# Finer ordering of a graph's edges, and per-edge weights fetched by an indirect DMA, in a relational graph layer

**Trace summary.** How to read it: one execution, slowest core, us unless ns; L and a number is a source line. 1 busy time by engine, 2 the same in 40 slices (tenths; PEclk the granted TensorE clock), 3 DMA queues, 4 the chain that set the end, 5 groups by cost and what they waited for, 6 DMA issues and landing times. The chain is left out here.

```text
span 4405.0 us, 55711 instructions
## 1 busy us (share of the span) xinstructions
PE 3941.7 (89%) x21016; PEld 3543.5 (80%) x21016; DVE 1663.1 (38%) x3189; ACT 762.2 (17%) x1129; POOL 763.6 (17%) x689
## 2 busy tenths in 40 slices
PE   2999999999999999999999959999989572989746
PEld 2999999999899999999999945555569472877635
DVE  6000000000454545454545124444443577214353
ACT  3111112112111111111111101111111110122201
POOL 1888840000000000000000025555520000000000
PEclk9999999999999999999999979999999785989868
DMA  3344433332222222222222237777731022111212
GB/s 97 84 106 106 104 86 103 104 101 84 96 76 92 75 94 74 95 74 95 75 92 76 80 110 214 220 219 219 220 115 39 1 95 86 34 47 43 61 38 95
DMA packets 147805, 432.13 MB, mean 98 GB/s; under 512 B 24274, under 2 KB 31561, under 8 KB 147679
## 3 DMA queue, kind: packets, MB, share of 16 engines
q1 hardware_dynamic: 109599, 294.27, 20.6%
q0 software_dynamic: 38080, 136.33, 11.6%
HBM read 275.17 MB, written 155.01 MB: 98 GB/s over the span
## 5 line engine op out<-in xcount | busy, mean ns | idle before, releaser
L143 PE MATMUL psum<-r_wh,ath 128*125 128x384 f32 x4320 | 1487.7, 344 | 4.7 <-PEq L646 3.5
L144 PE MATMUL psum<-r_wl,ath 128*125 128x384 f32 x4320 | 1459.4, 338 | 0.0
L146 PE MATMUL psum<-r_wh,atl 128*125 128x384 f32 x4320 | 1108.3, 338 | 0.0
L143 PEld LDWEIGHTS psum<-r_wh,ath 128*125 128x125 f32 x4320 | 802.7, 186 | 14.5 <-PEq L646 3.7
L144 PEld LDWEIGHTS psum<-r_wl,ath 128*125 128x125 f32 x4320 | 801.2, 185 | 0.0
L146 PEld LDWEIGHTS psum<-r_wh,atl 128*125 128x125 f32 x4320 | 780.3, 186 | 0.1
L728 POOL DMA_INDIRECT yg<-scratch_y,records x344 | 338.3, 983 | 2288.9 <-POOLq L522 1973.0
L578 ACT ACTIVATE ys<-psum 125x768 f32<-125x768 f32 x360 | 291.2, 809 | 1864.9 <-PE psum L146 1848.0
L595 DVE TENSOR_TENSOR r_wl<-r_raw,r_wh 128x4608 fp32r<-128x4608 f32 x35 | 173.6, 4959 | 906.1 <-ACT r_wh L582 903.8
L769 PE MATMUL psum<-yg,g_sel 128*125 128x384 f32 x1376 | 493.7, 502 | 0.3 <-issue 0.3
L618 DVE TENSOR_TENSOR count<-count,psum 125x1284 f32 x180 | 268.3, 1491 | 570.4 <-PE psum L654 570.4
(11 more groups left out here) (341 smaller groups left out, 3289.1 us busy)
## 6 DMA issues: line engine op xcount, KB each, us to landing
scratch_y<-ys SPq DMA_DIRECT2D x360, 375.0 KB
r_raw<-in_L_gnn_W_rel SPq DMA_DIRECT2D x34, 2304.0 KB, 28.0
room<-scratch_y SPq DMA_DIRECT2D x2, 3750.0 KB
yg<-scratch_y,records POOLq DMA_INDIRECT x344, 4.5
scratch_table<-records POOLq DMA_INDIRECT x330, 4.8
xs<-in_x SPq DMA_DIRECT2D x5, 750.0 KB
room<-in_x SPq DMA_DIRECT2D x10, 375.0 KB
scratch_x<-room SPq DMA_DIRECT2D x10, 375.0 KB
```

The lines of the kernel that those rows point to most:

```text
L143: nc.tensor.matmul(o, lh, rh, start=start, stop=False)
L144: nc.tensor.matmul(o, lh, rl, start=False, stop=False)
L146: last = nc.tensor.matmul(o, ll, rh, start=False, stop=stop)
```

**Starting point.**

| | us |
|---|---|
| time, median of 3 runs (lowest, highest) | 4403.43 (4401.9, 4404.93) |
| profiled execution: its own time, its span | 4406.72, 4405.0 |
| order, normalisation and transposition, ahead of the relation stage | 0 to 89 |
| scatter of the records on GpSimd, first and last start | 88.9, 609.1 |
| window 88 to 605 (relation products, no counting): TensorE busy of 517 | 515.32 |
| window 605 to 1112 (relation products, no counting): TensorE busy of 507 | 505.24 |
| first and last start of a counting product | 1120.5, 2449.0 |
| window 1120 to 2449 (relation products with counting): TensorE busy of 1329 | 1328.52 |
| gather of rows on GpSimd, first and last start | 2583.2, 3236.5 |
| TensorE over the span: busy, share | 3941.7, 89% |

**Reference program.**

```python
seg = edge_type * n + dst
agg = segment_sum(x[src], seg, num_segments=N_REL * n)
cnt = segment_sum(ones, seg, num_segments=N_REL * n)
mean = agg.reshape(N_REL, n, -1) / maximum(cnt, 1.0).reshape(N_REL, n, 1)
h1 = einsum('rni,rio->no', mean, W_rel) + x @ W_root + b_rgcn
xw = h1 @ W_gcn
deg = segment_sum(ones, dst, num_segments=n) + 1.0
dinv = rsqrt(deg)
norm = dinv[src] * dinv[dst]
out = segment_sum(xw[src] * norm[:, None], dst, num_segments=n) + xw * (dinv * dinv)[:, None] + b_gcn
```

**Patch.** An edge's key becomes its destination tile and the third (417 nodes) of the source range that its source lies in: 30 keys in place of 10. Each block of 128 edges holds edges of one key, so its counts lie in 417 source columns and 34 relation columns, 451 in all, and one product with one bank serves a block. The counts are kept by key. The counting moves from pairs 8 to 16 to pairs 4 to 11, with 48 blocks to a pair (384 in all, in place of 180 times two), and there are 368 blocks to gather in place of 344. After the counting the inverse counts are stored to device memory, and GpSimd gathers one value per edge, 128 to a DMA, 368 DMAs, while pairs 12 to 17 run. In the gather stage the transposes, the weights, ScalarE's copies and their waits are gone: VectorE forms the selector from the edge's destination and its gathered weight. The bias is added ahead of the sums in place of after them.

```diff
+THIRDS, TW = 3, 417
+KEYS = T * THIRDS
+CW = TW + R
+NSB = 4 * math.ceil((MOST_BLOCKS + T) / G / 4)
 NB = NSB * G
+NBP = NB + 2 * G
...
-assert NSBP >= NSB + 3
+PER_PAIR = sum(PER_TILE)
+COUNT_PAIRS = math.ceil((MOST_BLOCKS + T) / PER_PAIR)
+NCOUNT = COUNT_PAIRS * PER_PAIR
+AHEAD = 2
+COUNT_FROM = 4
...
-    "table": (EB * NBP, 4),
+    "table": (EB * NCP, FIELDS),
+    "inverse": (N * R, 1),
...
-                for k in range(T):
-                    link(nc.vector.tensor_scalar(hot[:, k, :], tid[:, :], float(k), None, ALU.is_equal))
-                    link(nc.vector.tensor_tensor_scan(inc[:, k, :], one[:, :], hot[:, k, :], 0.0, ALU.mult, ALU.add))
+                link(nc.vector.tensor_scalar(key[:, :], src, float(TW), None, ALU.is_ge))
+                link(nc.vector.scalar_tensor_tensor(key[:, :], src, float(2 * TW), key[:, :], ALU.is_ge, ALU.add))
+                link(nc.vector.scalar_tensor_tensor(rec[:, :, 1], key[:, :], -float(TW), src, ALU.mult, ALU.add))
+                link(nc.vector.scalar_tensor_tensor(key[:, :], tid[:, :], float(THIRDS), key[:, :], ALU.mult, ALU.add))
+                for k in range(KEYS):
+                    link(nc.vector.tensor_scalar(hot[:, k, :], key[:, :], float(k), None, ALU.is_equal))
+                    link(nc.vector.tensor_tensor_scan(inc[:, k, :], oneh[:, :], hot[:, k, :], 0.0, ALU.mult, ALU.add))
...
+                link(nc.vector.scalar_tensor_tensor(rec[:, :, 4].bitcast(U32), dst, float(R), typ, ALU.mult, ALU.add))
...
-                for k in range(T):
+                for k in range(KEYS):
                     dest = pos if k == 0 else tmp
                     link(nc.vector.scalar_tensor_tensor(dest[:, :], inc[:, k, :], off[:, k:k + 1], hot[:, k, :], ALU.add, ALU.mult))
...
+                link(nc.vector.tensor_scalar(kbt[:, :], sbi[:, :], starts[0:1, 1:2], None, ALU.is_ge))
+                for k in range(2, KEYS):
+                    link(nc.vector.scalar_tensor_tensor(kbt[:, :], sbi[:, :], starts[0:1, k:k + 1], kbt[:, :], ALU.is_ge, ALU.add))
+                link(nc.vector.tensor_copy(key_of[:, :], kbt[:, :]))
...
@@ -560,7 +590,10 @@
                 for s in range(SCATTERS):
                     sp.wait_ge(sct[s], 16 * len(range(s, EC, SCATTERS)))
                 sp.dma_start(table[:, :, :], tab_rows).then_inc(tl, 16)
-                pairs(COUNT_FROM, PAIRS - 2)
+                pairs(COUNT_FROM, COUNT_FROM + COUNT_PAIRS)
+                sp.wait_ge(iv, 1)
+                sp.dma_start(scr["inverse"].rearrange("(t p r) a -> p t (r a)", p=NT, r=R), inv_count[:, :, :]).then_inc(ivs, 16)
+                pairs(COUNT_FROM + COUNT_PAIRS, PAIRS - 2)
...
                 def onehots(s, c):
 
-                    link(nc.vector.tensor_copy(cur[s][:, :, :], table[:, bass.ds(c * G, G), :]))
-                    for g in range(G):
-                        nc.vector.tensor_scalar(src[s][:, g, 0:N], iota16[:, :], cur[s][:, g, 1:2], None, ALU.is_equal)
-                        nc.vector.tensor_scalar(dst[s][:, g, :], iota16[:, 0:NT], cur[s][:, g, 2:3], None, ALU.is_equal)
-                        ins = nc.vector.tensor_scalar(src[s][:, g, N:N + R], iota16[:, 0:R], cur[s][:, g, 3:4], None, ALU.is_equal)
-                    ins.then_inc(hot, 1)
-
-                def add(c):
-
-                    v = dve.value_load(tile_of[0:1, bass.ds(c, 1)], min_val=0, max_val=T - 1)
-                    o = count[:, bass.ds(v, 1), :].rearrange("p a (b n) -> p (a b) n", b=3)
+                    link(nc.vector.tensor_copy(cur[s][:, :], table[:, bass.ds(c, 1), :].rearrange("p a f -> p (a f)")))
+                    nc.vector.tensor_scalar(src[s][:, 0:TW], iota16[:, 0:TW], cur[s][:, 1:2], None, ALU.is_equal)
+                    nc.vector.tensor_scalar(dst[s][:, :], iota16[:, 0:NT], cur[s][:, 2:3], None, ALU.is_equal)
+                    nc.vector.tensor_scalar(src[s][:, TW:CW], iota16[:, 0:R], cur[s][:, 3:4], None, ALU.is_equal).then_inc(hot, 1)
+
+                def add(s, c):
+
+                    v = dve.value_load(key_of[0:1, bass.ds(c, 1)], min_val=0, max_val=KEYS - 1)
+                    o = count[:, bass.ds(v, 1), :].rearrange("p a n -> p (a n)")
                     dve.wait_ge(cm, c + 1)
-                    nc.vector.tensor_tensor(o, o, psum[0:NT, 4:7, 0:CB], ALU.add).then_inc(fl, 1)
-                    dve.wait_ge(fl, c + 2)
+                    nc.vector.tensor_tensor(o, o, psum[0:NT, 4 + s, 0:CW], ALU.add).then_inc(fl, 1)
+                    dve.wait_ge(fl, c + 1 + BANKS)
 
...
+                for c in range(AHEAD):
+                    onehots(c, c)
                 with dve.Fori(0, COUNT_PAIRS) as q:
-                    link.enter(q, PT)
-                    for n in range(PT):
...
+                        at = q * PER_PAIR + n
+                        onehots((n + AHEAD) % BANKS, at + AHEAD)
+                        add(n % BANKS, at)
+                        if n % (PER_PAIR // 2) == 6:
+                            half = n // (PER_PAIR // 2)
+                            dve.wait_ge(hi, q * 2 + (COUNT_FROM * 2 + half + 1))
+                            low(1 - half).then_inc(lo, 1)
                     link.leave(COUNT_PAIRS)
+
+                by_tile = count[:, :, TW:CW].rearrange("p (t c) r -> p t c r", c=THIRDS)
+                link(nc.vector.tensor_tensor(inv_count[:, :, :], by_tile[:, :, 0], by_tile[:, :, 1], ALU.add))
+                link(nc.vector.tensor_tensor(inv_count[:, :, :], inv_count[:, :, :], by_tile[:, :, 2], ALU.add))
+                link(nc.vector.tensor_reduce(deg[:, :], inv_count[:, :, :], AX.X, ALU.add))
+                nc.vector.tensor_scalar(deg[:, :], deg[:, :], 1.0, None, ALU.add).then_inc(dg, 1)
+                link(nc.vector.tensor_scalar(inv_count[:, :, :], inv_count[:, :, :], 1.0, None, ALU.max))
+                nc.vector.reciprocal(inv_count[:, :, :], inv_count[:, :, :]).then_inc(iv, 1)
...
                 def count_edges(s, c):
                     pe.wait_ge(hot, c + 1)
                     pe.wait_ge(fl, c + 1)
-                    for g in range(G):
-                        for i in range(3):
-                            last = nc.tensor.matmul(psum[0:NT, 4 + i, 0:CB], dst[s][:, g, :], src[s][:, g, i * CB:(i + 1) * CB],
-                                                    start=(g == 0), stop=(g == G - 1))
-                    last.then_inc(cm, 1)
+                    nc.tensor.matmul(psum[0:NT, 4 + s, 0:CW], dst[s][:, :], src[s][:, :], start=True, stop=True).then_inc(cm, 1)
...
                         rows_mm(n % 2, ath, atl, wh[s], wl[s], slice(t * NT, (t + 1) * NT)).then_inc(mm, 1)
                         if c is not None:
-                            count_edges(n % 2, c * PT + n)
+                            for i in range(PER_TILE[n]):
+                                at = sum(PER_TILE[:n]) + i
+                                count_edges(at % BANKS, c * PER_PAIR + at)
 
                 with pe.Fori(0, COUNT_PAIRS) as q:
                     pair(q + COUNT_FROM, q)
+                with pe.Fori(COUNT_FROM + COUNT_PAIRS, PAIRS - 1) as p:
+                    pair(p)
                 pair(PAIRS - 1)
...
+                pool.wait_ge(ivs, 16)
+                for b in range(NB):
+                    s = b % SCATTERS
+                    if b >= SCATTERS:
+                        pool.wait_ge(wts[s], 16 * (b // SCATTERS))
+                    pool.indirect_dma_start(out=table[:, b, 3:4], out_offset=None, in_=scr["inverse"],
+                                            in_offset=bass.IndirectOffsetOnAxis(table[:, b, 4:5].bitcast(U32), 0)).then_inc(wts[s], 16)
...
-            @block.scalar
-            def _(act):
-                act.wait_ge(ip, 1)
-                with act.Fori(0, LAST // 2) as p:
...
-                        v = act.value_load(tile_of[0:1, bass.ds(n, 1)], min_val=0, max_val=T - 1)
-                        act.wait_ge(trn, n + 1)
-                        nc.scalar.activation(inv[s][:, :, :], parts[:, :, bass.ds(v * NT, NT + 1)].bitcast(F32), ACT.Copy)
-                        nc.scalar.activation(relt[s][:, :, :], psum[0:R, 4 + s, 0:G * EB].rearrange("p (g e) -> p g e", g=G),
-                                             ACT.Copy).then_inc(rt, 1)
-
...
-                def transposes(s, n):
-                    for g in range(G):
-                        last = nc.tensor.matmul(psum[0:R, 4 + s, g * EB:(g + 1) * EB], rel[:, bass.ds(n * G + g, 1), :].rearrange("p a r -> p (a r)"),
-                                                identh[:, :], start=True, stop=True)
-                    last.then_inc(trn, 1)
-
-                def weights(s, n):
-                    pe.wait_ge(rt, n + 1)
-                    for g in range(G):
-                        for part in range(2):
-                            last = nc.tensor.matmul(psum[:, 6 + s, g * EB:g * EB + NT + 1], relt[s][:, g, :], inv[s][:, part, :],
-                                                    start=(part == 0), stop=(part == 1))
```

(173 more changed lines are left out.)

16 lines of the change are left out of this document (5 added, 11 removed).

**Predicted.** The prediction took TensorE to bound both the counting and the gather stage. Ordering's cost of 55 us, less gains of 95 in the counting and 90 in the gather stage, gave -130, so 4275 us, between 4210 and 4345.

**After the run.** The edit saved 2.5% of the run time.

The changed kernel takes 4293.65 us (median of 4 runs, 4284.42 to 4301.84); the ratio to the kernel before (4402.66 us, median of 4) is 0.9753, with a 95% interval of 0.9732 to 0.9775. The profiled execution took 4294.96 us, with a span of 4293.3.

What follows compares the result with a forecast made beforehand.

Steps and rivals of the forecast that it cites:

- The order stage: Ordering ahead of the normalisation: longer scans, position steps and block keys make some 65 us, about 10 hidden; cost 55 us.
- The counting: Relation stage: products costing 185 us give way to 384 costing about 75, less some 15 us more waiting; gain 95 us.
- The wait for the table itself: Start of the counting, four pairs earlier, just when the scatter ends: the wait grows by some 15 us.
- The gathered weights: Relation stage's last six pairs: 368 gathers at about 1.6 us need 590 us, hidden behind the pairs' 760.
- The gather stage: Transposes and weights leave TensorE; first row's fetch to the last takes 560 us, where it was 653; gain 90 us.
- The feared case: Gather stage: TensorE, waiting for rows, loses its clock; sums take 970 us, time about 4700; chance of slower 0.09.
- the 485 us: Gather stage: least time for the rows' 145 MB, at the rate that a DMA share of 0.73 gave 218 GB/s.

**Why the prediction came out as it did.**

The measured outcome has one main cause: the products that made the weights of the edges (116.2 us busy) and the transposes ahead of them (50.5) are gone from TensorE's queue in the gather stage, which TensorE bounds (busy for 600 of 600 us before). With that half of the change alone, on the blocks and the counting products of the kernel before and with the counting four pairs earlier so that the fetches of values have pairs to run beside, the kernel took 4247.92 us against 4406.18 beside it, and the gather stage fell from 681.8 to 511.9 us. The other half, the ordering by thirds with one counting product for a block, took 4449.03 us on its own, 43 more than the kernel before. The change as made, 4293.65 us, is the sum of a gain of some 160 us and a loss of some 45.

- **Range and direction.** The prediction was 4275 us, between 4210 and 4345, faster; measured were 4293.65. That the total is so near is in part luck, as two errors cancel: 55 us too much for the counting, 43 too little for the gather stage.
- **The order stage: right in size.** Forecast was a cost of 55 us, by counting twenty more scans and position steps at the durations of the trace before and one operation for each key over the list of blocks, less about 10 us hidden behind ScalarE's statistics. Measured: 57.3 us. Two slips about cancel: the terms listed add up to 59 us and not to 65, and the 28 operations for the keys took 0.61 us each in place of 0.5, beside a few that were not listed. The hidden part is there: VectorE waited 8.5 us for those statistics before, and not at all after. The scan over 330 elements takes 845 ns on 16-bit numbers as it did on 32-bit ones, so narrower numbers gave nothing back.
- **The counting: the step that failed.** Forecast was a gain of 95 us in the relation stage, by products that cost 185 us before (nine pairs at 148 less 127 are rather 189) and 75 after, and a wait of 15 more for the table. Measured were 40.5 us. The counting runs from 678.7 to 1828.1 us; without its 50 us of later waits that is about 1099 us for eight pairs, which take 127.5 each without counting (1020), so the 384 products cost about 79 us, as forecast. What the sum left out is TensorE's wait for one-hots: 23 waits, 49.8 us. Sixteen of them (29.5 us) stand behind VectorE's split of the next weight matrix into two parts (4.96 us, twice a pair), which sat where the two blocks that VectorE is ahead by did not cover it. The other seven (20.3 us) stand behind the turn of VectorE's loop from pair to pair, 6.1 to 6.4 us in which it stands idle. With only the split put three blocks later the sixteen were gone, the seven stayed (20.0 us), and the kernel took 4255.26 us, 38 less. The wait for the table itself was 15.5 us against 10.2, so the 15 us allowed for its growth were too many.
- **Why it had not waited so before.** The kernel before has the same splits and the same idle turns (eight, up to 6.2 us), and TensorE waited for one-hots in its counting once, 10.2 us for the table. VectorE was ahead by one step of two blocks, which is all that a tile of relation products carried; after, it is ahead by two blocks where a tile carries two or three. That this shorter lead is what let the turns through is argued from the traces, and no run with a longer lead shows it.
- **VectorE's work for a block shrank less than TensorE's.** VectorE is not short of time on the whole: it is busy for 629.14 of 1150 us in the counting. But the busy times of its adds, copies and one-hots come to 1.62 us a block after (622.5 us for 384) and came to 1.86 before (670 for 360), where TensorE's products went from 0.63 us a block (226.6 for 360) to 0.28 (106.7 for 384). A block's width fell from 1284 columns to 451, yet a one-hot of 34 columns takes 232 ns and one of 417 takes 334. The Trainium skill describes this for VectorE ("VectorE: DVE Perf Modes", the section on the TRN2 errata): an operation on data in SBUF carries a fixed cost per instruction, not a factor, about 150 cycles as measured there on a copy; at the 0.96 GHz that the page gives, some 156 ns, an estimate. The one-hots here agree in kind, as twelve times the columns cost 1.4 times the time, but not in size: the line through 232 and 334 ns leaves some 220 ns for no columns at all, an estimate, and that measurement decides.
- **The gathered weights: hidden but for a few us.** 368 fetches of single values ran from 1845.7 to 2337.3 us, 1.34 us each where 1.6 had been allowed, and ended 255 us ahead of the last relation product's copy, as forecast. In the pairs beside them TensorE waited seven times, 4.2 us together, for ScalarE to copy a result out; with the finer ordering and no fetches of values there was no such wait in these pairs.
- **The gather stage: right in its mechanism, mis-sized.** Forecast was a gain of 90 us, with the rows' fetches taking 560 us in place of 653. They took 530.3, and the stage as a whole gave 133.2: the bias is no longer added at its end, and the sums run at 0.33 us a pass, the lower bound of the forecast (0.33 to 0.36), where 560 us left room for more. The start still costs: TensorE is idle for 61 of 71 us there (46 of 68 before), as VectorE takes no sum before the 3.75 MB of root rows have landed and the bias is on them.
- **The feared case: not met.** TensorE waiting for rows and losing its clock would have given 4700 us. In the steady part the granted clock was 1.00 (2.4 GHz) with TensorE busy for 475.69 of 480 us, though the DMA engines' share rose to 0.88: behind the first wait of 16.7 us TensorE waited for rows 2.1 us in all. With 344 blocks it was the same, 428.62 of 430 us busy at a share of 0.89 and 300 GB/s. So the 485 us that the forecast took as the least time for the rows, by scaling 218 GB/s at a share of 0.73 up to a full share (some 299 GB/s), was no floor.
- **What the finer ordering costs in the gather stage.** More keys leave more blocks partly filled. The prediction counted the 24 more blocks into the sums (1472 passes) but never asked what the gather stage would give without them: 36.7 us more (548.6 against 511.9). Together with the 57.3 us of the order stage that is 94 us for a relation stage that is 51.4 us shorter (2505.2 with the old counting, 2453.8 with the new). Even with the split of the weight matrix moved, the changed kernel (ratio 0.9654, 0.9638 to 0.967) can't be told from the one with gathered weights alone (0.9645, 0.9629 to 0.9662).

What stays open is the greater part of the 17 us by which the relation stage with the fetches of values (2453.8 us) is longer than the one without them (2437.1). Some 10.7 us of it lie between the first scatter and the last counting product (1681.9 against 1671.2 us), ahead of the first fetch of a value, so they are not the fetches' own; of the other 6, 4.2 are the seven waits above. Each figure is from one trace, and the runs of the changed kernel alone lie up to 17 us apart.

**What to carry to other kernels.**

When a change has two parts that meet in one stage, price each against the kernel without the other: here a finer ordering looked like part of the gain and was a loss of about 45 us. Count what an ordering adds downstream, in blocks that are not full, along with what it saves upstream. And when one engine's work for a step shrinks much more than its partner's, look at the partner's longest single instruction and at the turn of its loop: work made ahead has to cover these, not the mean.

**What the runs showed of the hardware that had not been expected.**

- A gather of 128 single values of 4 bytes costs GpSimd as much as one of 128 rows of 3072 bytes: the median of one is 944 ns in both rows of the gathers above, and the landing takes 4.2 and 4.5 us.
- Turning a tile's counts into 32-bit numbers, behind the gather stage, took 802 ns (median) for a row of 1250 before and 1445 for three pieces of 417 in rows of 451 after, for ten tiles; no run isolates what that costs.
- Clearing the counts took twice as long after: 5.41 us for 6420 elements that the trace shows as 32-bit, 11.33 us for 13530 shown as 16-bit, 0.84 ns an element in both. The Trainium skill ("VectorE: DVE Perf Modes", the section on zero memsets) says that a clear takes one cycle for each element whatever its size. These two clears agree that the size makes no difference. At the 0.96 GHz that the same page of the Trainium skill gives (its section on specifications), one cycle is 1.04 ns, an estimate; the 0.84 ns measured is less, and the measurement decides. The clear lies off the path here: TensorE is busy for 511.34 of 513 us from 147 to 660 us, with the clear at 148.2.
